# Gates of the running sums shared with GpSimd, and two norms done chunk by chunk in four banks, in a Mamba-like mixer with a mixture of experts

**Profiler page.** How to read it: one execution, slowest core, us unless ns; L and a number is a source line. 1 busy time by engine, 2 the same in 40 slices (tenths; PEclk the granted TensorE clock), 3 DMA queues, 4 the chain that set the end, 5 groups by cost and what they waited for, 6 DMA issues and landing times.

```text
span 55.0 us, 919 instructions; the slowest of 8 cores (54.5 to 55.0 us)
## 1 busy us (share of the span) xinstructions
PE 49.2 (90%) x300; PEld 38.4 (70%) x300; DVE 39.0 (71%) x98; ACT 34.4 (63%) x60; POOL 25.0 (45%) x40
## 2 busy tenths in 40 slices
PE   4999999999999999999999999999999999995000
PEld 4994372242579999999698888887889989972000
DVE  0000569999368599989888989295999699838930
ACT  4400387989979999405489976629890887910600
POOL 6988940594000369999980000007919538000000
PEclk9999999999999999999999999999999999999995
DMA  0499798995000000000000000000000000000033
GB/s 0 80 327 229 192 266 249 304 285 212 5 0 12 0 0 0 0 6 0 0 0 0 0 0 0 0 0 6 0 0 12 0 0 0 0 0 0 0 95 95
DMA packets 1988, 3.27 MB, mean 59 GB/s; under 512 B 192, under 2 KB 1216, under 8 KB 1984
## 3 DMA queue, kind: packets, MB, share of 16 engines
q1 hardware_dynamic: 1984, 3.22, 20.7%
HBM read 2.95 MB, written 0.26 MB: 59 GB/s over the span
## 4 chain that ended last, share of the span: by engine, by line
PE 79%; DVE 11%; ACT 3%; issue 1%; DVEq 1%; ACTq 0%
PE psD L239 10%; PE psC L239 7%; PE psD L234 5%; PE psD L233 5%; PE psD L232 5%; PE psD L276 4%; DVE conv L680 3%; PE psA L242 3%; DVE conv L665 3%; PE psD L281 2%; PE psA L330 2%; PE psC L232 2%; PE psC L234 2%; PE psC L233 2%; PE psA L326 2%; PE psD L292 2%
## 5 line engine op out<-in xcount | busy, mean ns | idle before, releaser
L1043 POOL TENSOR_TENSOR h_l<-conv,h_h 128x512 fp32r<-128x512 f32 x2 | 2.6, 1307 | 8.8 <-ACT h_h L599 8.8
L239 PE MATMUL psD<-const-float32-0.0 128*128 128x128 f32 x32 | 5.7, 352 | 0.8 <-PEq L1111 0.8
L592 ACT ACTIVATE s_act<-psD,lead 128x512 f32<-128x512 f32 x8 | 5.4, 685 | 1.0 <-PE psD L234 0.5
L239 PEld LDWEIGHTS psD<-const-float32-0.0 128*128 128x128 f32 x32 | 5.4, 261 | 0.7 <-issue 0.7
L893 DVE CAST pick_r<-pick 128x1024 fp32r<-128x1024 f32 x1 | 0.8, 755 | 6.1 <-POOL pick L983 6.1
L239 PE MATMUL psC<-const-float32-0.0 128*128 128x128 f32 x32 | 4.7, 282 | 0.0
L504 ACT ACTIVATE conv<-psA,lead 128x512 f32<-128x512 f32 x2 | 1.5, 768 | 4.4 <-PE psA L242 4.4
L239 PEld LDWEIGHTS psC<-const-float32-0.0 128*128 128x128 f32 x32 | 4.0, 191 | 0.1
L1027 POOL TENSOR_TENSOR w_l<-w_raw,w_h 128x768 fp32r<-128x768 f32 x2 | 3.6, 1806 | 0.0
L1043 POOL TENSOR_TENSOR h_l<-term,h_h 128x512 fp32r<-128x512 f32 x2 | 2.6, 1300 | 1.9 <-ACT h_h L599 1.9
L1004 POOL TENSOR_TENSOR decayed_z_c<-ae,sz_c 128x256 f32<-128x256 f32 x1 | 0.7, 727 | 5.9 <-ACT ae L537 5.9
(11 more groups left out here) (230 smaller groups left out, 159.4 us busy)
## 6 DMA issues: line engine op xcount, KB each, us to landing
w_raw<-w_dram SPq DMA_DIRECT2D x3, 384.0 KB, 9.3
w_raw<-w_dram SPq DMA_DIRECT2D x1, 576.0 KB, 8.8
lead<-lead_dram SPq DMA_DIRECT2D x1, 352.0 KB, 3.7
lead<-lead_dram SPq DMA_DIRECT2D x1, 288.5 KB, 4.2
out_dram<-o_tm SPq DMA_DIRECT2D x2, 128.0 KB, 1.9
wdt_sb<-w_dt_dram SPq DMA_DIRECT2D x1, 224.0 KB, 4.9
wout_gate<-w_out_gate_dram SPq DMA_DIRECT2D x1, 132.0 KB, 5.8
wz_sb<-w_z_dram SPq DMA_DIRECT2D x1, 96.0 KB, 4.1
```

What stands on the lines that cost most here:

```text
L239: pe.matmul(dst[:, 0:P], nothing, nothing, start=True, stop=True)
L592: act.activation(s_act[:, k % 2], ps_g[k], ACT.Silu, bias=b13[:, 0, k:k + 1]).then_inc(g_silu_done, 1)
L1043: pool.tensor_tensor(h_l[:, k], h[k], h_h[:, k].bitcast(F32), ALU.subtract).then_inc(hidden_low[k], 1)
```

**Starting point.**

| what | us |
|---|---|
| time, median of 3 runs (lowest to highest) | 57.25 (57.19 to 57.39) |
| the profiled execution's own time | 57.01 |
| its span on the slowest core | 55.0 |
| TensorE (PE) busy | 49.2 |
| VectorE (DVE) busy | 39.0 |
| ScalarE (ACT) busy | 34.4 |
| GpSimd (POOL) busy | 25.0 |

**Computes.**

```python
xz = einsum('bld,ed->ble', x, W_in); x_inner, z = split(xz, 2)       # x (4, 1024, 128), 192 inner channels
x_conv = silu(depthwise_conv3(x_inner) + conv_b)
dt = softplus(einsum('blc,ec->ble', x_conv, dt_w) + dt_b)
A_exp = exp(A * dt)
y = cumsum(x_conv * dt * A_exp, axis=1) * A_exp                      # running sum over the tokens
y = (y + x_conv * Dp) * silu(z)
x = _layernorm(x + einsum('bld,dc->blc', y, W_out.T))                # the first norm: x1
scores = softmax(x @ gate_w.T); combine = weights of the two best of 8 experts
y = sum over experts of combine * ((silu(x @ W1 + B1) * (x @ W3 + B3)) @ W2 + B2)
z = the same with one shared expert, not weighted
out = _layernorm(x + y + z)                                          # the second norm
```

**Change tried.** GpSimd makes the gate products of the first half of A and of C, from sums that the scans now write to SBUF; DVE has the three scans and then the gate of the second half of A alone. TensorE projects the first half of A, then C, then the second half. The four chunks of the first norm lie in four banks, each with its own semaphore step; the variance of chunk 1 is a sum of squares on ScalarE, the others come from DVE, the means are no longer subtracted, and ScalarE norms chunks 1, 0 and 3, DVE chunk 2. At the end the last two experts are done for the first half and then for the second; the sum is transposed by a matmul with the centring matrix, chunks 0 and 1 get their variance from squares on ScalarE, 2 and 3 from DVE, and DVE norms chunks 0, 1 and 2, ScalarE chunk 3. Several PSUM tiles move to other banks, and there are fewer matmuls of zeros.

```diff
+        sums_a, sums_c = sb("sums_a", [P, HALF]), sb("sums_c", [P, HALF])
...
         psC = psum("psC", [P, T])
-        psZA, psZC = psum("psZA", [P, T]), psum("psZC", [P, T])
+        psZ = psum("psZ", [P, 2 * T])
+        psZA, psZC = psZ[:, 0:T], psZ[:, T:2 * T]
...
-        ps_carry = psZC[:, T - 1:T]
-
-        ps_out = tuple(bank[:, 0:2 * DS].rearrange("p (c n) -> p c n", c=2) for bank in (psA, psZA))
-        ps_turn = psC[:, 0:HALF], psZC[:, 0:HALF]
-        ps_fold_gate, ps_fold = psZC[:, 0:NE], psZC[:, NE:NE + 2 * DS].rearrange("p (t n) -> p t n", t=2)
+        ps_carry = psC[:, T - 1:T]
+
+        ps_out = tuple(bank[:, c * T:c * T + DS] for bank in (psA, psZ) for c in range(2))
+        ps_scores = tuple(bank[:].rearrange("p (c n) -> p c n", c=2)[:, :, P:DS] for bank in (psA, psZ))
+        ps_turn = psC[:, 0:HALF], psDC[:, 0:HALF]
+        ps_fold_gate, ps_fold = psC[:, 0:NE], psC[:, NE:NE + 2 * DS].rearrange("p (t n) -> p t n", t=2)
         ps_weights = psDF
-        ps_sum, ps_fin = (psDC[:, 0:HALF], psC[:, 0:HALF]), (psDF[:, 0:HALF], psDO[:, 0:HALF])
-        ps_c = (psZA[:], psA[:, 0:T])
+        ps_sum = (psZC[:, 0:HALF], psA[:, T:T + HALF])
+        ps_c = (psZA, psA[:, 0:T])
...
-        g_banks, u_banks = (psDF, psDO, psDC, psZA[:]), (psA[:, T:2 * T], psZC[:], psA[:, 0:T], psC[:])
+        g_banks, u_banks = (psDF, psC[:], psZC, psZA), (psDO, psDC, psA[:, 0:T], psA[:, T:2 * T])
         ps_g, ps_u = [g_banks[b] for b in bank_of], [u_banks[b] for b in bank_of]
+        ps_fin = [ps[:, 0:P] for ps in (ps_g[7], ps_u[7], ps_g[8], ps_u[8])]
...
-                sp.wait_ge(out_ready, 2 * i + 2)
+                sp.wait_ge(out_ready[i], 2)
...
+
+            def keep_warm_adding_zero(n):
+
+                for _ in range(n):
+                    pe.matmul(ps_out[3][:, 0:P], nothing, nothing, start=False, stop=False)
...
+            def project_y_a(i):
+                pe.wait_ge(y_ready_a[i], 1)
+                for c in (2 * i, 2 * i + 1):
+                    last = project_out_a(y_a, c, stop=(i == 1))
+                    if i == 1:
+                        last.then_inc(out_projected, 1)
+
             def project_y_c():
                 pe.wait_ge(y_ready_c, 1)
                 for c in (0, 2, 1, 3):
-                    project_out_c(y_c, c, stop=False)
-
-            def project_y_a(i):
-                pe.wait_ge(y_ready_a, i + 1)
-                for c in (2 * i, 2 * i + 1):
-                    last = project_out_a(y_a, c, stop=(c % 2 == 1))
-                last.then_inc(out_projected, 1)
+                    last = project_out_c(y_c, c, stop=(c < 2))
+                    if c < 2:
+                        last.then_inc(out_projected, 1)
...
                 for c in (2 * i, 2 * i + 1):
-                    pe.wait_ge(x1_ready, c + 1)
+                    pe.wait_ge(x1_ready[c], 1)
...
                 pe.wait_ge(w13_low, k // GROUP + 1)
                 if k == 2:
-                    pe.wait_ge(scores_scaled, 1)
-                if k == 3:
                     pe.wait_ge(scores_scaled, 2)
                 if k == 5:
                     pe.wait_ge(weights_copied, 1)
+                if k == 1:
+                    pe.wait_ge(x1_copied, 1)
                 if k > 3:
                     pe.wait_ge(g_silu_done, used_before[k])
...
-            def expert_2(k):
+            def expert_2(k, halves=(0, 1)):
                 pe.wait_ge(w2_low, k // GROUP + 1)
                 pe.wait_ge(hidden_low[k], 1)
-                for i in range(2):
+                for i in halves:
                     at = slice(i * HALF, (i + 1) * HALF)
                     mm3(ps_sum[i], w2_h[:, k], w2_l[:, k], h_h[:, k, at], h_l[:, k, at],
                         start=False, stop=(k == LAST)).then_inc(layer_2_done, 1)
...
             def turn_sum(i):
+
                 pe.wait_ge(fin_ready, i + 1)
                 for c in (2 * i, 2 * i + 1):
-                    last = pe.transpose(ps_fin[i][:, c % 2 * P:(c % 2 + 1) * P], fin[:, c * P:(c + 1) * P], ident[:])
-                last.then_inc(fin_turned, 1)
+                    pe.matmul(ps_fin[c], fin[:, c * P:(c + 1) * P], center[:, 0:P],
+                              start=True, stop=True).then_inc(fin_turned, 1)
...
-            keep_warm(psC, 2)
+            keep_warm(psZC, 2)
             fold_out()
             project_input()
-            keep_warm(psC, 2)
+            keep_warm_adding_zero(2)
             project_skip()
-            keep_warm(psC, 1)
+            keep_warm_adding_zero(1)
             combine_totals()
-            keep_warm(psC, 4)
+            keep_warm_adding_zero(4)
             pe.wait_ge(term_ready[AF], 1)
-            keep_warm(psC, 6)
+            keep_warm_adding_zero(4)
+            project_y_a(0)
             project_y_c()
-            project_y_a(0)
-            keep_warm(psC, 1)
             project_y_a(1)
-            keep_warm(psDF, 8)
+            keep_warm(psDF, 3)
             turn_x1(0)
+            keep_warm(psDF, 1)
...
-            for k in (3, 4, 5, 6, 8, LAST):
+            for k in (3, 4, 5, 6):
                 expert_2(k)
+            for i in range(2):
+                expert_2(8, (i,))
+                expert_2(LAST, (i,))
             turn_sum(0)
             turn_sum(1)
...
+            def square_x1():
+
+                act.wait_ge(out_projected, 2)
+                act.activation(squares[:, 0], ps_out[1][:, 0:P], ACT.Square, scale=P ** -0.5,
+                               accum_out=mean_var[:, 0, 2:3]).then_inc(x1_squared, 1)
+
             def x1_inv_std(i):
                 at = slice(2 * i, 2 * i + 2)
-                act.wait_ge(x1_mean_ready, i + 1)
-                act.activation(log_var[:, at], mv[:, at, 1], ACT.Ln, bias=eps[:, 0:1]).then_inc(x1_log_ready, 1)
+                act.wait_ge(x1_var_ready, i + 1)
+                if i == 0:
+                    act.wait_ge(x1_squared, 1)
+                var = mean_var[:, 1, 1:NCH:2] if i else mean_var[:, 0, 1:3]
+                act.activation(log_var[:, at], var, ACT.Ln, bias=eps[:, 0:1]).then_inc(x1_log_ready, 1)
                 act.wait_ge(x1_log_ready, i + 1)
                 act.activation(rstd[:, at], log_var[:, at], ACT.Exp, scale=-0.5).then_inc(x1_rstd_ready, 1)
 
+            def norm_x1(c):
+                act.wait_ge(x1_rstd_ready, c // 2 + 1)
+                act.activation(r[:, c], ps_out[c][:, 0:P], ACT.Copy, scale=rstd[:, c:c + 1]).then_inc(x1_ready[c], 1)
+
+            def square_sum(c):
+                act.wait_ge(fin_turned, c + 1)
+                act.activation(squares[:, c + 1], ps_fin[c], ACT.Square, scale=P ** -0.5,
+                               accum_out=var2[:, c:c + 1]).then_inc(fin_squared, 1)
+
             def sum_inv_std(i):
+                if i == 0:
+                    act.wait_ge(fin_squared, 2)
+                else:
+                    act.wait_ge(fin_var_ready, 1)
                 at = slice(2 * i, 2 * i + 2)
-                act.wait_ge(fin_mean_ready, i + 1)
-                act.activation(log_var2[:, at], mv2[:, at, 1], ACT.Ln, bias=eps[:, 0:1]).then_inc(fin_log_ready, 1)
+                act.activation(log_var2[:, at], mean_var2[:, :, 1] if i else var2[:], ACT.Ln,
+                               bias=eps[:, 0:1]).then_inc(fin_log_ready, 1)
                 act.wait_ge(fin_log_ready, i + 1)
                 act.activation(rstd2[:, at], log_var2[:, at], ACT.Exp, scale=-0.5).then_inc(fin_rstd_ready, 1)
+
+            def norm_sum(c):
+                act.wait_ge(fin_rstd_ready, c // 2 + 1)
+                act.activation(o_tm[:, c], ps_fin[c], ACT.Copy, scale=rstd2[:, c:c + 1]).then_inc(out_ready[c // 2], 1)
...
             split_b2()
+            square_x1()
             x1_inv_std(0)
+            norm_x1(1)
+            norm_x1(0)
             x1_inv_std(1)
+            norm_x1(3)
...
+            square_sum(0)
+            square_sum(1)
             sum_inv_std(0)
             sum_inv_std(1)
+            norm_sum(3)
...
-            def cumulate(sums, first, done):
-                dve.tensor_tensor_scan(sums, sums, zeros[:, 0:1].broadcast_to([P, HALF]), first,
+            def cumulate(sums, terms, first, done):
+                dve.tensor_tensor_scan(sums, terms, zeros[:, 0:1].broadcast_to([P, HALF]), first,
                                        ALU.add, ALU.add).then_inc(done, 1)
 
             def cumulate_a(i):
@@ -730,26 +783,21 @@
                 dve.wait_ge(term_ready[AF], 1)
                 if i == 1:
                     dve.wait_ge(summed_a, 1)
-                cumulate(psDO[:, HALVES[i]], psDO[:, HALF - 1:HALF] if i else total[:, 0:1], summed_a)
+                terms = psDO[:, HALVES[i]]
+                cumulate(terms if i else sums_a[:], terms, sums_a[:, HALF - 1:HALF] if i else total[:, 0:1], summed_a)
 
             def cumulate_c():
 
                 dve.wait_ge(term_ready[C], 2)
                 dve.wait_ge(carried, 1)
-                cumulate(psDC[:, HALVES[1]], carry[:], summed_c)
-
```

(156 more changed lines are left out.)

**Predicted.** One chain of waits, mainly DVE's, was taken to bound the kernel up to the experts' matmuls and from last sum to store. Savings of 0.55 and 0.75 us gave 57.25 - 1.3 = 55.95, predicted as 56.0 us, range 55.5 to 56.8.

**Outcome.** Slower: a run takes 0.69% more time than it did.

The kernel after takes 57.72 us (median of 7 runs, 57.53 to 57.87) against 57.34 us for the kernel before in the same comparison: a ratio of 1.0069, with a 95% interval of 1.0044 to 1.0094. It is slower by 0.7%, where 56.0 us was predicted. The profiled execution took 57.72 us, its span is 55.6 us. One of the seven runs of the kernel before was slow (62.90 us), as were two of the five of the kernel with GpSimd's delay alone further down (63.09 and 59.88 us): ratios are taken from fast runs, and so is the time given for that kernel.

The account below looks back on a forecast made before the run.

Parts of the forecast that it names:

- The step that failed: Whole kernel: everything lost by the stretch of waits before the experts' matmuls and that from last sum to store comes off the end.
- priced GpSimd's two products by themselves: Gates before the experts: GpSimd's product of the same shape takes 0.73 us, 0.3 longer than DVE's.
- The first stretch: DVE's sums, gates and norms, with TensorE waiting, until the experts' matmuls run back to back: put at 0.55 us shorter.
- 0.8 won: Ahead of the last scan: two gates leave DVE, so the second half's last gate and y come about 0.8 us earlier.
- 0.3 given back: Gate of C on GpSimd: y_c reaches TensorE some 0.5 us later, its eight matmuls delaying y's second half; about 0.3 back.
- the rest: First norm: DVE's pairs, 0.71 us for two chunks, are shared with ScalarE, which has much queued; little is won.
- The tail: From the last sum to the store, bounded by DVE: put at 0.75 us shorter.
- Bringing the first half's sum forward: Tail: three second-half matmuls, 0.12 us a step, no longer delay the first half's sum: 0.35 us, partly hidden.
- the norms behind the second root: Tail: four norms in a row, 1.39 us, become three on DVE beside one on ScalarE.
- The sum of the two stretches: Both stretches together save 1.3 us, taking 57.25 to 55.95 us.
- The way to be slower that the forecast named: Ahead of the transposes: TensorE idles, its clock halves, two dozen steps lose 2.9 us, about 58.9 us; slower given 0.08.

**Why the prediction was wrong: the splits that the gates pushed into the routing.**

**Main cause.** The two gates went to GpSimd, which was free at that moment but had splits of the expert weights lined up behind (subtractions that leave the weights' low part, of 0.5 to 1.8 us). The splits came about 2 us later, and the last three then ran beside DVE's choice of the experts, a row of small operations of 32 columns or less. Two of these took 1.01 and 1.43 us instead of 0.19 and 0.18, TensorE waited 1.38 us for the routing weights and for DVE's products that stand behind the routing, and the stretch from the first expert to the spreading of the weights grew from 7.52 to 9.03 us. With only the last three splits held back until the routing was over, that stretch was 7.52 to 7.55 us on all eight cores, as before, the kernel took 56.53 us instead of 57.72, and the span from the copy of the folded weights to the last norm fell from 35.74 to 34.25 us. With only the delay of GpSimd put into the kernel before, by two products that nobody reads, the stretch grew from 7.52 to 8.36 us and that kernel was slower by 1.6%.

**Why it blocks.** What waited were operations with both inputs in SBUF, beside GpSimd splits that read SBUF. DVE's subtraction for the low part of x1, with one input in PSUM, took 0.42 us beside a GpSimd split of 1.84 us:

```profile
26.61 1.84 POOL L1072 TENSOR_TENSOR w_l<-w_raw,w_h 128x768 fp32r<-128x768 f32 x1
...
26.96 0.42 DVE L832 TENSOR_TENSOR x1l<-psC,x1h 128x256 fp32r<-128x256 f32 x1
```

DVE's additions of the same shape near the end, with GpSimd idle, take 0.42 us too. The Trainium skill, page "SBUF — State Buffer", section "Who interferes with whom", says that a DVE instruction with two SBUF inputs contends with a GpSimd instruction that reads SBUF; by its section "SBUF: two separate sides", whoever starts first holds the shared port pair for its whole instruction and the other waits. The traces agree with it: each of the long operations ends about 0.05 us behind a GpSimd instruction. That the splits make DVE wait is shown by the runs; that it is over this port is argued from these lines and the page, as no run moved an operation's inputs.

**The step that failed** is the sentence that everything the two stretches (up to the first expert, and from the last sum to the store) lose comes off the end. It put what lies between them at nothing; the stretch from the first expert to the spreading grew by 1.51 us, more than the two others won. The forecast left out what the moved work pushes back on the engine that receives it. It priced GpSimd's two products by themselves, while GpSimd's queue had no slack in the 7 us before the routing, since the last split ended at 28.70 and the routing's first such operation began at 28.73. The trace of before showed these two numbers side by side, and no way to be slower that the forecast named runs over GpSimd's queue.

**The first stretch**, put at 0.55 us, gave 0.73 (10.35 to 9.62 us from the copy of the folded weights to the first expert). GpSimd's gates took 0.72 us each, as the forecast had read from a product of the same shape. With the gates back on DVE and all else as in the kernel after, the stretch takes 10.22 us: the gates are worth 0.60 us, where the forecast had about 0.5 (0.8 won, 0.3 given back), and the rest 0.13, where it had next to nothing. Its path was only partly right: it let y of the second half decide, but that half's variance lay ready at 25.43 and ScalarE, busy with the first two chunks, came to it at 25.72.

**The tail**, put at 0.75 us, gave 0.49 to the end of the span and 0.60 to the last norm (3.69 to 3.09 us behind the start of the last expert's last matmul). Bringing the first half's sum forward, counted at 0.35 us with a note that part is hidden, did not reach the end by itself: the second half's addition starts 0.31 us behind the start of the last matmul, against 0.32 before, and its chain of turning, variance and root ends last. Of the 0.60 us the norms behind the second root gave 0.35 (0.76 to 0.41 us), one round in place of four in a row; the other 0.25 is that this root ends sooner, 2.68 us behind the start of the last matmul instead of 2.93, with variances shared between ScalarE and DVE.

**The sum of the two stretches** came out right, in part by luck, as one was put 0.18 us too low and the other 0.15 too high (to the last norm); and it could not be seen in the time. 1.3 us were forecast, and with the three splits held back the distance to the last norm is 1.27 us shorter than before (35.52 to 34.25). About 0.75 us of it arrive in the measured time (57.27 to 56.53). On the slowest cores of the two profiled executions the span is 0.7 us shorter: the store behind the last norm is 0.43 us longer there, and the inputs came 0.14 us later. Why the store is longer stays open.

**The way to be slower that the forecast named**, TensorE idling ahead of the first transposes with its granted clock falling to half, did not come: the granted clock is 1.00 in every stretch of the kernel after, although TensorE now waits for 0.50 us ahead of these transposes.

**What to carry to other kernels.**

Before work is moved to an engine with a low busy share, read what stands in its queue behind that place, by when the last of it must be done, and what the other engines do in the time that it slides into. Between DVE and GpSimd this held even where no data passes, as two GpSimd products that nobody reads cost 0.9 us: keep GpSimd's long operations off the moments in which DVE runs a row of short ones from SBUF. One wait of GpSimd on DVE's last routing step turned this change's ratio from 1.0069 into 0.9865.

**What was not expected of the hardware.**

A DVE operation that waits does not always get in at GpSimd's next change of instruction. In the kernel after the comparison `level` began to wait at 29.51 beside the small split of the experts' bias (29.43 to 29.91) and ended at 30.94, behind the split that followed it; with that last split held back it ended right behind the bias, after 0.46 us. In the kernel before with GpSimd's delay alone, `above` waited 1.45 or 1.46 us through the same pair on three cores, and the small `n_above` 1.39 or 1.40 us on the other five. Yet at the change ahead of the bias a waiting operation got in each time. What decides it stays open.

A sum of squares on ScalarE costs a second instruction: 0.28 us for 128 x 128 and 0.19 us to read the accumulator, 0.37 us for both as they overlap (24.18 to 24.55).
